# Second FFN of a three-layer block on one core: the down products of a second shared block moved behind the expert tiles

**Profiler page.** How to read it: one execution, slowest core, us unless ns; L and a number is a source line. 1 busy time by engine, 2 the same in 40 slices (tenths; PEclk the granted TensorE clock), 3 DMA queues, 4 the chain that set the end, 5 groups by cost and what they waited for, 6 DMA issues and landing times.

```text
span 1243.9 us, 23936 instructions
## 1 busy us (share of the span) xinstructions
PE 1061.9 (85%) x7554; PEld 578.1 (46%) x7557; DVE 669.6 (54%) x1483; ACT 868.9 (70%) x1243; POOL 458.8 (37%) x675
## 2 busy tenths in 40 slices
PE   8998999948779688988898989888989878966985
PEld 4557888725445222222222222222245768865753
DVE  7896777638688422332233353465668545333544
ACT  4255766624678899999999999999961546654500
POOL 3005555365440334231313234313141564655172
PEclk9999999978889799999999999999999998999897
DMA  9903545433665321010101130201065344544352
GB/s 301 270 1 98 157 152 155 132 110 101 183 200 169 103 66 52 18 52 18 52 18 52 38 99 18 78 18 44 1 207 182 111 141 137 156 121 128 107 167 89
DMA packets 125719, 133.82 MB, mean 108 GB/s; under 512 B 13225, under 2 KB 111889, under 8 KB 125617
## 3 DMA queue, kind: packets, MB, share of 16 engines
q1 hardware_dynamic: 109056, 90.95, 23.0%
q0 software_dynamic: 14448, 39.47, 11.3%
q10 hardware_dynamic: 2112, 2.10, 0.5%
HBM read 80.43 MB, written 52.04 MB: 106 GB/s over the span
## 4 chain that ended last, share of the span: by engine, by line
PE 31%; ACT 24%; issue 13%; another core or an unknown queue 8%; DVE 2%; POOL 1%; ACTq 1%; DMA 0%; DVEq 0%; POOLq 0%
ACT wide L2107 20%; PE banks L2494 7%; PE banks L1991 6%; PE banks L2508 4%; PE banks L2422 3%; PE banks L1965 2%; PE banks L1486 2%; PE banks L2482 2%; PE banks L1489 2%; PE banks L2431 1%; POOL wide L2113 1%; PE banks L1488 1%; PE banks L2005 1%; PE banks L1471 1%
## 5 line engine op out<-in xcount | busy, mean ns | idle before, releaser
L2107 ACT ACTIVATE wide<-banks 128x1536 f32<-128x1536 f32 (+1 forms) x384 | 491.9, 1479 | 5.9 <-PE banks L1965 4.3
L1991 PE MATMUL banks<-wide,attn_attend_v_now 128*32 128x512 f32 (+3 forms) x2560 | 288.2, 541 | 1.7 <-POOL wide L2113 1.6
L2113 POOL TENSOR_SCALAR_AFFINE_SELECT wide<-wide 128x256 f32<-128x256 f32 (+1 forms) x320 | 118.2, 398 | 388.4 <-ACT wide L2107 384.7
L1965 PE MATMUL banks<-attn_attend_q_now,attn_attend_k_now 32*128 32x512 f16 (+3 forms) x1280 | 151.0, 355 | 55.9 <-ACT wide L2107 53.9
L1965 PEld LDWEIGHTS banks<-attn_attend_q_now,attn_attend_k_now 32*128 32x128 f16 x1280 | 38.7, 91 | 291.3 <-ACT wide L2107 245.2
L2494 PE MATMUL banks<-f_xnt 128*128 128x128 f32 x752 | 108.4, 290 | 40.8 <-ACT f_xnt L2583 31.6
L687 POOL DMA_INDIRECT f_region<-xn_rows,f_token_of x79 | 76.1, 963 | 134.5 <-DVE f_token_of L927 79.3
L2494 PEld LDWEIGHTS banks<-f_xnt 128*128 128x128 f32 x752 | 98.3, 204 | 45.5 <-issue 22.7
L2158 DVE COPY sums<-banks 128x512 f32<-128x512 f32 x32 | 22.1, 691 | 162.7 <-PE banks L1991 162.7
L2606 POOL DMA_INDIRECT last_rows_in<-xn_rows,f_spare x72 | 68.4, 950 | 76.7 <-PE banks L2482 32.5
L550 PE MATMUL banks<-f_region,wide 128*128 128x128 f32 x632 | 86.9, 281 | 7.6 <-issue 4.3
(11 more groups left out here) (379 smaller groups left out, 1806.2 us busy)
## 6 DMA issues: line engine op xcount, KB each, us to landing
y_half<-f_xnt SPq DMA_DIRECT2D x94, 128.0 KB
y_slots<-wide SPq DMA_DIRECT2D x79, 128.0 KB
attn_v<-f_more SPq DMA_DIRECT2D x32, 256.0 KB
attn_attend_v_now<-attn_v SPq DMA_DIRECT2D x32, 256.0 KB, 3.2
x_res<-L_attn_x SPq DMA_DIRECT2D x8, 512.0 KB, 7.5
xn_rows<-f_w_all SPq DMA_DIRECT2D x8, 512.0 KB, 4.5
attn_q<-attn_lines_q_out SPq DMA_DIRECT2D x8, 512.0 KB
attn_k<-attn_lines_k_out SPq DMA_DIRECT2D x8, 512.0 KB
```

Source lines behind the costliest of these rows:

```text
L1965: last = pe.matmul(score[i % SLOTS][:, j, column:column + columns(u)], k_now[rows, kt * P:(kt + 1) * P], q_now[rows, qc * QW + c0:(qc + 1) ...
L1991: last = pe.matmul(out_bank[qc][rows, c0:QW], v_now[:, kt, rows], probs[:, place, column:column + columns(u)], start=(kt == 0), stop=(u == ...
L2107: act.activation(probs_flat[:, at:at + width_of[i]], score_flat[i % SLOTS][:, 0:width_of[i]], ACT.Exp, scale=SCALE).then_inc(sem.exp_done, 1)
L2113: pool.affine_select(out=part, in_=part, compare_op=ALU.is_ge, fill=0.0, base=0, pattern=[[0, part.shape[1]], [1, P]], channel_multiplier= ...
```

**Starting point.**

| what | value |
|---|---|
| median of 3 runs | 1238.56 us (1238.19 to 1242.65) |
| profiled execution, its own time | 1245.56 us |
| profiled execution, span | 1243.9 us |
| mean granted TensorE clock | 0.957 |
| PE busy | 1061.9 us (85%) |
| ACT busy | 868.9 us (70%) |
| DVE busy | 669.6 us (54%) |
| POOL busy | 458.8 us (37%) |

**Computes.**

```python
def _L0_ffn_ref(x, ...):
    weights, idx = _gate(xf, gate_w, gate_b)              # top 2 of 16 experts
    h = silu(xf @ We1 + be1) * (xf @ We3 + be3)           # width 128, per expert
    y = combine(weights, h @ We2 + be2)
    z = silu(xf @ ws1 + bs1) * (xf @ ws3 + bs3) @ ws2 + bs2   # shared, width 256
    return (y + z).reshape(shape)

x = x + 0.5 * _L0_ffn_ref(_layernorm(x), ...)
x = x + _L0_attn_ref(_layernorm(x), ...)
x = x + 0.5 * _L0_ffn_ref(_layernorm(x), ...)
```

**Modification.** The down step and the addition of block 2 move from before the turns to behind them, in front of those of block 3. The product of block 2 is written to `w_down[:, 0:2, :]`, which served as the stage of the last normalized rows, so the wait for the store of those rows comes before `multiply(2)`. The waits on `z_added` that guarded the start of the turns ask for two blocks where they asked for three. Behind the turns VectorE takes products, additions and returned rows in another order.

```diff
--- before.py
+++ after.py
@@ -2377,8 +2377,9 @@
     fetch_of = lambda t: fetched[t % BACK_RING]
     fetches = lambda t: 16 * TOPK * (BLOCKS // 2 + t // BACK_RING + 1)
     combine_at = {n: t for t, n in enumerate(COMBINE_AT)}
-    kept_prod = s.lin[:]
-    s_prod_of = lambda i: kept_prod if i == SHARED_FIRST - 1 else s_prod[i % 2]
+    kept_prod = {SHARED_DOWN: w_down[:, 0:2, :], SHARED_DOWN + 1: s.lin[:]}
+    assert SHARED_FIRST == SHARED_DOWN + 2
+    s_prod_of = lambda i: kept_prod.get(i, s_prod[i % 2])
 
     def sync(sp):
         sp.wait_ge(before.exp_done, ends.exps)
@@ -2469,7 +2470,6 @@
         routing.count(pe, bank[7])
         shared_down(1)
         shared_up(3)
-        shared_down(2)
         pe.wait_ge(sem.silu_ready, 2 * SHARED_FIRST)
         pe.wait_ge(sem.prod_ready, SHARED_FIRST)
         pe.wait_ge(first.shifted, 2)
@@ -2504,7 +2504,7 @@
             if n >= 2:
                 pe.wait_ge(sem.y_ready, n - 1)
             else:
-                pe.wait_ge(sem.z_added, 2 * (SHARED_FIRST - 1))
+                pe.wait_ge(sem.z_added, 2 * SHARED_DOWN)
             pe.matmul(bank[4 + m][:, 0:D], prod_t[:, at, :], w_all[:, bass.ds(expert, 1), UP:UP + D].rearrange("p o f -> p (o f)"),
                       start=True, stop=True).then_inc(sem.y_done, 1)
 
@@ -2524,6 +2524,7 @@
         pe.wait_ge(sem.prod_done, TURNS)
         shared_up(SHARED_FIRST)
         pe.wait_ge(sem.y_ready, TURNS)
+        shared_down(SHARED_DOWN)
         for i in range(SHARED_FIRST + 1, BLOCKS):
             shared_down(i - 2)
             shared_up(i)
@@ -2628,7 +2629,7 @@
         pool.wait_ge(sem.prod_ready, SHARED_FIRST)
         for n in range(ROWS - ROWS // 4, ROWS):
             bring(n)
-        pool.wait_ge(sem.z_added, 2 * (SHARED_FIRST - 1))
+        pool.wait_ge(sem.z_added, 2 * SHARED_DOWN)
         pool.wait_ge(s.stored[2], 16 * 2)
         for n in range(ROWS, TURNS):
             if n == LENT_FROM:
@@ -2692,6 +2693,8 @@
         add_shared(0)
         routing.pick(dve, 1, 1)
         routing.weigh(dve, 1)
+        dve.wait_ge(first.turned, DC * BLOCKS)
+        dve.wait_ge(s.stored[2], 16 * 2)
         multiply(2)
         routing.keep_counts(dve, 1, bank[7])
         routing.offset(dve, 1)
@@ -2701,10 +2704,7 @@
         routing.split_slots(dve)
         multiply(3)
         routing.name_experts(dve, 1)
-        add_shared(2)
         dve.wait_ge(sem.experts_loaded, 16 * 6)
-        dve.wait_ge(first.turned, DC * BLOCKS)
-        dve.wait_ge(s.stored[2], 16 * 2)
 
         def add_down_bias(n, expert):
             at = n % ROUND
@@ -2724,7 +2724,7 @@
 
         def combine_first(t):
             dve.wait_ge(fetch_of(t), fetches(t))
-            if t < BT * (SHARED_FIRST - 1) or t >= TILES - 2:
+            if t < BT * SHARED_DOWN or t >= TILES - 2:
                 dve.wait_ge(sem.z_added, 2 * (t // BT) + t % BT // 2 + 1)
             dve.scalar_tensor_tensor(tile(t), back(t, 0), core.weight[:, 0, t:t + 1], tile(t), ALU.mult, ALU.add).then_inc(sem.first_added, 1)
 
@@ -2775,28 +2775,30 @@
             add_shared(i)
 
         dve.wait_ge(first.bs2_added, HB + 2 * HB)
-        combine(BACK_LATE, HT - 1)
+        combine(BACK_LATE, HT)
         multiply(4)
-        combine(HT - 1, HT)
+        finish(2)
+        combine(HT, HT + 1)
         finish(3)
-        combine(HT, HT + 3)
+        combine(HT + 1, HT + 4)
         multiply(5)
-        combine(HT + 3, HT + 4)
+        combine(HT + 4, HT + 5)
         finish(4)
-        combine(HT + 4, HT + 7)
+        combine(HT + 5, HT + 8)
         multiply(6)
-        combine(HT + 7, HT + 8)
+        combine(HT + 8, HT + 9)
         finish(5)
-        combine(HT + 8, HT + 12)
+        combine(HT + 9, HT + 12)
         multiply(7)
+        combine(HT + 12, HT + 14)
         finish(6)
-        combine(HT + 12, HT + 14)
         finish(7)
         combine(HT + 14, TILES)
 
     return Programs(sync, tensor, scalar, gpsimd, vector, (sem, row_loaded, row_stored))
 
 
+SHARED_DOWN = 2
 INVERT_AT, BACK_FIRST, BACK_RING = 22, 4, 2 * BT
 OUT_PARTS = [(t, t + 4) for t in range(0, TILES - 4, 4)] + [(TILES - 4, TILES - 2), (TILES - 2, TILES - 1), (TILES - 1, TILES)]
 BACK_TURN = HALF_TURNS + ROWS + LENT + 6
```

**Outcome.** The kernel needs nearly the same time, 0.39% more.

| what | before | after |
|---|---|---|
| median, 42 runs each, beside each other | 1241.22 us (1228.15 to 1251.94) | 1245.76 us (1235.63 to 1252.76) |
| profiled execution, its own time | 1245.56 us | 1236.08 us |
| profiled execution, span | 1243.9 us | 1234.4 us |

The ratio is 1.0039, with a 95% interval of 1.0023 to 1.0055: 0.4% slower. Single runs of either kernel scatter by more than ten microseconds, and the profiled execution of after happens to be a quick one, so the two spans must not be subtracted. What can be compared is the length of a stretch inside each trace.

A forecast was written before the change was run, and what follows sets the result against it. The end was set either by ScalarE's late release (1.7 us gained, about 1237 us) or by TensorE's chain (5.9 - 1.7 = 4.2 us more, about 1243); a point between, nearer the first, gave 1239.0 us, range 1232 to 1245.

The forecast's parts named there:

- about 1.7 us come off the start of the turns: Start of the turns: without the down step, the first turn waits for VectorE's product of block 3, gaining about 1.7 us.
- a gain at the start would carry through the 94 turns: Turns, paced by TensorE and ScalarE: the 1.7 us shift should reach the first returned row behind them.
- no price for the order: Behind the turns: reordered returned rows appeared only as a possible gain, halving ScalarE's 22.20 us idle stretch, about 1228 us.
- what the moved step costs on TensorE: Behind the turns: 3.6 us of work and about 2.3 us of waiting make TensorE about 5.9 us later into block 5.
- the delay is absorbed: Behind the turns: if ScalarE's release has its own time, TensorE's lateness vanishes and 1.7 us are gained, about 1237 us.
- the idle stretch of ScalarE: Behind the turns: ScalarE idles 22.20 us until 1214.40 although its bank had been ready since about 1200.
- TensorE's chain ending last: Behind the turns: if TensorE's chain sets the end, 5.9 - 1.7 = 4.2 us more, about 1243 us.

**Why the prediction was wrong, and where it was right.**

Below, "up 3" is the up step of block 3, the last TensorE work before the turns once the down step of block 2 is moved away, and "up 4" is the first step of the shared part behind the turns. "The tail" is the time from the start of up 4 to the end of the last returned row. "Turned rows" are the first TensorE work of a turn.

**What the change came to.** The kernel became 0.4% slower (1.0039, 1.0023 to 1.0055): 1245.76 us against 1241.22. Forecast had been 1239.0 us, as good as no change from 1238.56. Of the 6.8 us between forecast and result, 2.7 are the kernel before itself, whose median was 1238.56 in three runs and 1241.22 in 42; the other 4.1 are the change. The main cause, as far as it is shown, is that the move saves nothing where it removes work: with the down step of block 2 left out of the kernel before altogether, the ratio was 0.9996 (0.9976 to 1.0017). What makes the kernel slower, and not only equal, isn't settled. Of the parts tried alone, only VectorE's new order behind the turns is clear of the scatter: put into the kernel before, it gave 1.0031 (1.0008 to 1.0054). Yet with the old order put back into the changed kernel the ratio was 1.0018 (0.9994 to 1.0042), and the changed kernel itself gave 1.0008 (0.9986 to 1.0029) in a second comparison of 12 runs.

**Step that failed: "about 1.7 us come off the start of the turns".** The forecast took the end of the product of block 3 from one trace, in which it starts at 964.08, right at the end of up 3. (Its rows give 967.41 - 965.49 = 1.9 us and not 1.7; that isn't what went wrong.) From the product of block 2 to that of block 3 VectorE is busy for 10.4 us without a pause in the traces of both kernels, mostly with routing work, and TensorE needs 10.5 us for the down and up steps beside it, so a lag of VectorE stays. In the eleven traces the product of block 3 starts 7.0 to 8.6 us after the start of up 3, in eight of them 8.1 to 8.4, while up 3 itself takes 7.0. The trace that the forecast used has the 7.0, and it has it because TensorE was late and not because VectorE was early. There the 20 matmuls behind a gap of 2.47 us took 10.44 us, at a granted clock of 0.83 over that stretch; in all ten other traces they took 8.75, as in the first trace of the changed kernel (first two rows: before, last two: after):

```profile
932.32 0.68 PE L2461 MATMUL banks<-ident,f_spare 128*128 128x128 f32 x4 [2.47 <-issue]
932.82 10.44 PE L2422 MATMUL banks<-f_xnt,f_more 128*128 128x512 f32 x20
...
925.42 0.66 PE L2462 MATMUL banks<-ident,f_spare 128*128 128x128 f32 x4 [1.76 <-issue]
925.91 8.75 PE L2423 MATMUL banks<-f_xnt,f_more 128*128 128x512 f32 x20
```

With the down step there, TensorE is busy until 10.3 us after the start of up 3, and VectorE's lag is hidden; without it TensorE idles for 2.3 to 2.9 us. And in six of the seven traces without the step the first turn's up step, right behind that gap, takes 2.04 to 2.05 us where 1.13 is the rule, at a granted clock of 0.50 to 0.59 over the 2.9 us behind the gap, so that the third turn starts 12.5 to 12.9 us after the start of up 3 where it started at 12.2. The 0.4 to 0.7 us by which the first turn comes sooner in these six are paid back at once. Only the first trace of the changed kernel, whose clock stayed at 1.00 behind a gap of 2.26 us, kept 1.0 us. The Trainium skill says in "TensorE: Matmul & The Clock Gate", "What's actually happening", that a gate in front of the array halves its clock to 1.2 GHz when the engine has been idle. The six traces agree with that, with 1.00 over the 7 us before the gap and 0.50 to 0.59 behind it.

That a gain at the start would carry through the 94 turns wasn't tested either. From the third turn's rows to up 4 the eleven traces take 200.9 to 210.1 us, a scatter in which one microsecond can't be followed.

**A second step that may have failed: no price for the order.** The forecast counted VectorE's reordered products, additions and returned rows only as a chance of a gain. Put alone into the kernel before, the order cost 0.3%, or some 4 us. The other two comparisons above don't confirm that price within the change, and how it would get to the end stays open: the tail of the one trace with the order alone is 62.7 us, where it was 62.6.

**What was right: what the moved step costs on TensorE.** The forecast was 3.6 us of work and 2.3 us for the waits that it brings, 5.9 in all. With half of the last gathers left out of both kernels, so that TensorE sets the tail, up 5 starts 5.9 us later in the changed kernel (16.2 against 10.3 us after up 4), the tail is 6.1 us longer, and the kernel takes 4.7 us more. A size was off in the full kernel: up 5 came 7.6 us later, since down 3 took 5.4 us instead of 3.6, with a granted clock of 0.68 over the 5.3 us behind the 2.2 us gap. With half of the gathers the same gap of 2.19 us left the clock at 1.00, and down 3 took 3.69 us.

**What was right: the delay is absorbed.** The forecast put more weight on the idle stretch of ScalarE swallowing the delay than on TensorE's chain ending last. The tail of the kernel before is 62.6 us, of which TensorE's steps take about 45 (four up steps of 6.9 us from start to start, five down steps of 3.5); leaving out 16 of the 32 gathers of returned rows brings it to 47.7 us and takes every unexplained release with it. In the full kernel the changed kernel's tail came to 64.7 and 62.3 us, and to 65.3 with the step left out: the step has no price there that can be told from the scatter of single traces. The medians say the same. In one comparison the changed kernel took 1232.96 us with the step and 1233.26 without it, and the intervals of their ratios, 0.9986 to 1.0029 and 0.9996 to 1.0045, leave the step at most 0.0033, or 4 us, and not 5.9. So it is by chance that the measured 4.5 us (1245.76 - 1241.22) lie near the 4.2 us that the forecast gave for TensorE's chain ending last. What was wrong was to book 1.7 us of gain beside the absorbed delay.

**What stays open.** Why ScalarE and VectorE are released late while GpSimd issues its gathers back to back is not known; ScalarE was some 14 us late in the kernel before and up to 26 in the kernel with products three tiles later. That the gathers are the condition was shown by halving them, and the mechanism was not. Instruction fetches aren't it, as far as the profile shows: in the kernel before none falls between 1195 and 1230 us. Nor is it settled why 42 runs gave 1.0039 and 12 later ones 1.0008, beyond that the intervals overlap.

**What to carry to other kernels.**

Before work is moved out of a stretch, ask which engine arrives next behind it: a step that fills another engine's lag is free where it stands, and taking it out leaves an idle TensorE that can come back at half its clock. Read that lag in more than one trace: here the one trace at hand had TensorE itself 1.7 us late, and so the other engine seemed to be on time. To know what a moved step costs in its new place, leave it out there and also take away what may hide it; here the same step cost nothing that could be seen among 32 gathers and 4.7 us among 16. Where single traces scatter by more than the effect, compare stretches within several traces and put the whole kernels' medians beside each other.

**What the runs showed of the hardware that was not expected.**

- While GpSimd issued 30 of its 32 gathers back to back, Silus on ScalarE and additions on VectorE started many microseconds after the profile shows their operands ready: in the kernel before, the first Silu of block 6 at 1214.40, although up 6 had started at 1198.19 and a quarter of it takes under 2 us. In the kernel with products three tiles later the same Silu came at 1222.68, with up 6 started at 1194.31. With 16 gathers no such wait is left in either kernel's tail, and the kernel before is 15 us shorter.
- Gaps of 2.58 to 2.86 us in TensorE's work at the start of the turns were followed by a granted clock of 0.50 to 0.59 over the next 2.9 us in six traces; behind a gap of 2.26 us in the first trace of the changed kernel the clock stayed at 1.00.
- A gap of 2.19 us behind the turns was followed by 0.68 over the next 5.3 us in both traces of the changed kernel, and by 1.00 over the next 3.5 us with half of the gathers left out. So in these traces the length of the gap alone doesn't tell whether the clock falls.
